# Attention's first batch: rounded query and key rows sent within SBUF instead of by way of DRAM

## The chip, the cores and the metric

One Trainium2 chip, one core of it. The time is the device time of one execution in microseconds (us). PE is TensorE, DVE VectorE, ACT ScalarE, POOL GpSimd, SP (SyncE) the queue that issues most transfers. SBUF is the memory on the core, of 128 partitions; PSUM holds matmul results; DRAM is the chip's large memory.

## The reference, cut to what matters

The program is a chain of six residual layers over x of shape (8, 512, 128). The change touches the second, an attention with 16 heads of 8 elements and rotary position coding:

```
def _L0_attn_ref(x, w_qkv, w_out, b_out):
    qkv = (x @ w_qkv).reshape(b, t, 3, N_HEADS, D_HEAD)
    q, k, v = ...                                   # each (b, 16, 512, 8)
    q = q * cos + rotate_half(q) * sin              # the same for k
    scores = einsum('bhqd,bhkd->bhqk', q, k) / sqrt(D_HEAD)
    out = einsum('bhqk,bhkd->bhqd', softmax(scores), v)
    return out.transpose(...).reshape(b, t, d) @ w_out + b_out

x = x + 0.5 * _L0_ffn_ref(_layernorm(x), ...)       # experts, top 2 of 8
x = x + _L0_attn_ref(_layernorm(x), ...)            # the layer of the change
x = x + 0.5 * _L0_ffn_ref(_layernorm(x), ...)       # experts again
x = x + 0.5 * _L1_ffn_ref(...); x = x + _L1_attn_ref(...); x = x + 0.5 * _L1_ffn_ref(...)
```

## The kernel before

Three stages follow one another: the sorting and the experts of the first layer (up to about 192 us), the attention with the second expert layer's routing (`heads_stage`, from 192 to some 740 us with the experts' tiles behind it), and the tail with the last three layers. Each engine's program is written out by hand; semaphores order them.

`heads_stage` runs over the 8 batches. An `iteration(t)` has 64 steps `k`; in the iteration of batch u (`now`) the scores of batch u are made, the maxima of batch u + 1 from its middle on (`maximum_in`), and at the steps that `USUAL` or, for the first two iterations, `FIRST` names, the transpose (`XT`), the query products (`Q`, and `QR` with the rotated weights) and the key products (`K`, `KR`) of batch u + 2 (`ahead`), and the values (`V`) of batch u + 1 (`nxt`). For batch 0 all this happens in the iterations -2 and -1: in -2 its query and key products, in -1 the values and the first 16 of its 32 maxima (`LAG`), beside the products of batch 1. This stretch, from the first maximum matmul to the first score matmul, is called the lead phase below.

A query or key block has 128 rows, 16 heads by 8 elements; head pairs lie so that partitions 0 to 63 hold the even heads (par 0) and 64 to 127 the odd ones (par 1). Rope is DVE's product with cos (L1371) and with sin (L1375), POOL's sum `rotated` (L1011), ACT's cast `hi` to a rounded format (L1332) and POOL's rest `lo` = rotated - hi (L1013). The matmuls of maxima (L1108) and scores (L1089) want for each head 32 rows, four groups of 8: hi, lo, hi, lo for the queries (`qx`), hi, lo, lo, hi for the keys (`kx`), and a row more (`MAX_ROW`) for the negated maximum. A matmul result has element d of 8 head slots in 8 neighbouring partitions, and `qx` wants it as one partition with 8 slots of 512. This move of 64 partitions by 2 KB to 8 partitions by 16 KB goes by way of DRAM: `spill` writes hi, lo (and hi again for the keys) to `spilled`, and `expand(at, q)` reads back a quarter of the slots, 16 partitions by 4 KB at a time, and fills the row of the maximum (L936) with two small transfers. `expanded[par][q]` tells PE that a quarter has landed; the 16 maxima of the lead phase need quarters 0 and 1.

For batch 0, SP spills par 0 and ACT spills par 1 (`send_first`, at the start of ACT's iteration -1, ahead of its copy of the values); both then wait for all spills. SP reads the queries' quarters 0 and 1 back, ACT the keys' quarters 0 and 1, and SP later quarters 2 and 3.

In POOL's iteration -1 the order is: rope of batch 1's queries, the second half of the gathers for batch 2 (L2445), rope of its keys. DVE takes these gathers at step 18 (L2461). SP's order in iteration -1 is spill, expand of quarters 0 to 3, load for batch 3 (L2430), store of the combined batch 2 (L941), then `place_max` of batch 0 (L901), for which the first score matmul waits.

Of the kernel before, what the change touches and what calls it, by code (L numbers as in the profile page):

```python
# [18 lines left out]
P = 128  # L19
# [716 lines left out]
def heads_stage(nc, name, src, whole_src, dst, const, w, r, slots, w_route, r_next, slots_next, down, split_w):  # L736
# [18 lines left out]
    COUNT, NORM, BACK, PROJECT, ROUTE_XT, LOGITS = 1, (7, 10, 13, 16), 21, 24, 38, 41  # L755
    USUAL = dict(V=28, XT=45, Q=48, QR=51, K=56, KR=59, TURN=(54, 4, 19, 35))
    FIRST = {-2: dict(V=None, XT=1, Q=3, QR=5, K=7, KR=9, TURN=(None,) * 4),
             -1: dict(V=0, XT=0, Q=0, QR=3, K=10, KR=13, TURN=(18,) + (None,) * 3)}
    POSITIONS, GATES, CHOICE = (2, 4, 6), (9, 12, 15), (42, 44, 46, 47, 50, 53, 54)
    EARLY_TILES, EARLY_UNITS = 8 * (B - 2) - 7, B - 2  # L760
    LIST = 57
# [5 lines left out]
    with ExitStack() as ctx:  # L767
# [23 lines left out]
        value_ps = ps("value_ps", [P, T])  # L791
        names = ("xt_copied qk_done cos_done sin_done rope_done hi_done lo_done v_done v_copied "
                 "max_done row_max_done m_turned m_negated score_done exp_done value_done ot_copied "
                 "turned inv_done o_done back_done back_copied project_done set_up k_filled q_filled")
        (xt_copied, qk_done, cos_done, sin_done, rope_done, hi_done, lo_done, v_done, v_copied,
         max_done, row_max_done, m_turned, m_negated, score_done, exp_done, value_done, ot_copied,
         turned, inv_done, o_done, back_done, back_copied, project_done, set_up, k_filled, q_filled) = [sem(n) for n in names.split()]
        set_done = [sem(f"set_done{k}") for k in range(2)]
        res_loaded = [sem(f"res_loaded{k}") for k in range(2)]
        res_done = [sem(f"res_done{k}") for k in range(2)]  # L800
# [46 lines left out]
        def product_ps(at, which):  # L847

            if at.u or which == 0:
                return misc_ps[:]  # L850
            return ring_ps[which // 2][:, which % 2, :]

        def rows(buf, head):
            at = 64 * (head % 2)
# [39 lines left out]
        with nc.Block(no_gpsimd_drain=True) as block:  # L894
            @block.sync
            def _(sp):
# [7 lines left out]
                def spill(at):  # L904


                    for n in range(2):
                        sp.wait_ge(lo_done, at.u * 2 + n + 1)

                        for q in range(4):  # L910
                            sp.wait_ge(expanded[at.par][q], EXPANDS * at.pair)
                        for part, source in enumerate((hi[n], lo[n], hi[n])[:2 + n]):
                            for par in range(2 if at.u else 1):
                                sp.dma_start(spilled[at.par, n, par, part].rearrange("d s t -> (d s) t"),
                                             source[64 * par:64 * par + 64, :].bitcast(F32)).then_inc(spill_done[at.par], 16)

                def expand(at, q):
                    if at.u == 0:

                        sp.wait_ge(q_filled, 32)  # L920
                    slots = slice(2 * q, 2 * q + 2)
                    for n, wide in ((0, qx), (1, kx)):
                        if n and at.u == 0 and q < 2:
                            continue
                        for par in range(2):
                            for pair in range(2):
                                to = 64 * par + 2 * DH * pair
                                start = pair if n else 0
                                sp.dma_start(wide[at.par][to:to + 2 * DH, slots, :].bitcast(F32),
                                             spilled[at.par, n, par, start:start + 2, :, slots, :]  # L930
                                             .rearrange("l d s t -> (l d) s t")).then_inc(expanded[at.par][q], 16)

                    sp.wait_ge(k_filled, 1)
                    for par in range(2):
                        row = 64 * par + MAX_ROW
                        sp.dma_start(qx[at.par][row:row + 1, slots, :].bitcast(F32),  # L936
                                     kx[0][MAX_ROW + 1:MAX_ROW + 2, 0:2, :].bitcast(F32)).then_inc(expanded[at.par][q], 16)

                def keep(at):
                    sp.wait_ge(norm.combined[at.par], at.pair + 1)  # L940
                    sp.dma_start(src_v[at.u], norm.x[at.par][:]).then_inc(kept[at.par], 16)  # L941

                def iteration(t):
                    if at := t.after(1):
                        spill(at)
                    if at := t.after(0):
                        place_max(at, 1)
                    if at := t.after(1):
                        sp.wait_ge(spill_done[at.par], SPILLS * (at.pair + 1))

                        if prev := t.after(-1):
                            sp.wait_ge(score_done, (prev.u + 1) * PAIRS)
                        expand(at, 0)
                        expand(at, 1)
                    if at := t.after(0):
                        place_max(at, 2)
                    if t.u == B - 1:

                        sp.wait_ge(score_done, (B - 1) * PAIRS)
                        for n, wide in enumerate((qx, kx)):  # L960
                            sp.dma_start(wide[0][:].bitcast(F32), split_w[n]).then_inc(split_loaded, 16)
                    if t.u == B:

                        for par in range(2):
                            sp.wait_ge(norm.combined[par], B // 2)
                        for n in range(ASKED):
                            experts.load(sp, n)
                    if at := t.after(1):
                        expand(at, 2)
                        expand(at, 3)  # L970
                    if at := t.after(-1):
                        sp.wait_ge(y_done[at.par], at.pair + 1)
                        sp.dma_start(dst_v[at.u], y[at.par][:]).then_inc(y_stored[at.par], 16)
                    if at := t.after(0):

                        sp.wait_ge(y_done[at.par], at.pair)
                        sp.wait_ge(kept[at.par], 16 * (at.pair + 1))
                        sp.dma_start(res[at.par][:], src_v[at.u]).then_inc(res_loaded[at.par], 16)
                        place_max(at, 3)
                    if at := t.after(4):  # L980
                        norm.load(sp, at)
                    if at := t.after(3):
                        if at.u != 1:
                            keep(at)
                        if at.u == 2:
                            keep(t.after(2))
                    if t.u == -3:

                        sp.wait_ge(set_up, 1)
                        for low in range(2):  # L990
                            row = 64 * low + MAX_ROW
                            sp.dma_start(qx[1][row:row + 32, :, :].bitcast(F32),
                                         qx[0][row:row + 32, :, :].bitcast(F32)).then_inc(q_filled, 16)
                    if at := t.after(1):
                        place_max(at, 0)
# [257 lines left out]

            @block.scalar
            def _(act):
                def send_first():

                    for n in range(2):
                        act.wait_ge(lo_done, n + 1)
                        for part, source in enumerate((hi[n], lo[n], hi[n])[:2 + n]):  # L1260
                            act.dma_start(spilled[0, n, 1, part].rearrange("d s t -> (d s) t"),
                                          source[64:P, :].bitcast(F32)).then_inc(spill_done[0], 16)
                    act.wait_ge(spill_done[0], SPILLS)
                    for q in range(2):
                        slots = slice(2 * q, 2 * q + 2)
                        for par in range(2):
                            for pair in range(2):
                                to = 64 * par + 2 * DH * pair
                                act.dma_start(kx[0][to:to + 2 * DH, slots, :].bitcast(F32),
                                              spilled[0, 1, par, pair:pair + 2, :, slots, :]  # L1270
                                              .rearrange("l d s t -> (l d) s t")).then_inc(expanded[0][q], 16)

                def iteration(t):
                    past, prev, now, nxt, ahead = [t.after(n) for n in range(-2, 3)]
                    V, XT, Q, QR, K, KR, TURN = steps(t)
                    if nxt and nxt.u == 0:
                        send_first()
                    for k in range(STEPS):
                        if now and k % 2:
                            n = k // 2  # L1280
# [46 lines left out]
                        for n, at_step in ((0, QR + 4), (1, KR + 4)):  # L1327
                            if ahead and k == at_step:
                                act.wait_ge(rope_done, ahead.u * 2 + n + 1)

                                act.wait_ge(spill_done[1 - ahead.par], SPILLS * (ahead.pair + ahead.par))
                                nc.scalar.copy(hi[n][:], rotated[:]).then_inc(hi_done, 1)  # L1332
                        for n in tile_steps(t, k):
                            if n == -2:

# [1241 lines left out]
```

## Time and profile before

| | us |
|---|---|
| median of 3 runs | 1104.81 |
| lowest, highest | 1101.73, 1108.93 |
| the profiled execution | 1106.68 |
| its span in the profile | 1104.9 |
| PE, DVE, ACT, POOL busy | 865.4, 787.5, 577.6, 387.5 |
| mean granted clock of TensorE | 0.92 of full |

The profile shows one execution. The span runs from its first to its last record; the time of the execution is 1.8 us longer. Busy times of the engines overlap.

### The profile page before, as it was taken

How to read it: one execution, taken by the hardware profiler on the slowest of the kernel's cores; microseconds unless marked ns; L12 is line 12 of the kernel's file. 1: busy time of each engine (PE TensorE's matmuls, PEld its weight loads, DVE VectorE, ACT ScalarE, POOL GpSimd, SP SyncE). 2: the span in 40 equal slices, each digit the busy share in tenths (PEclk: the TensorE clock that was granted, in tenths of full speed). 3: DMA queues.
4: the chain of work that ended last, by engine and by line, in shares of the span. 5: the costliest groups of instructions: out<-in, count | busy, mean ns of one | idle time of the engine just before them, and what ended most of it. 6: DMA issues, size and time to landing. Idle time of an engine off the chain costs nothing. (4 is left out here: it accounts for less than half of the span.)

```text
span 1104.9 us, 18968 instructions
## 1 busy us (share of the span) xinstructions
PE 865.4 (78%) x5072; PEld 491.6 (44%) x5072; DVE 787.5 (71%) x2174; ACT 577.6 (52%) x1138; POOL 387.5 (35%) x441
## 2 busy tenths in 40 slices
PE   3369897346889889888889888887899647699666
PEld 3258786112323333333333333346778524367433
DVE  5776753657879897988887888635766579577553
ACT  1236666502666665656665666653445235445365
POOL 2777300645341261613230412114665411111032
PEclk9999999565999998999998999868999968999899
DMA  8535432464324251514142320412333144211143
GB/s 256 122 108 173 134 123 73 112 147 112 107 66 119 49 146 29 146 52 113 51 108 59 86 80 17 177 45 60 87 88 86 50 133 124 69 47 48 48 120 90
DMA packets 128129, 106.60 MB, mean 96 GB/s; under 512 B 22752, under 2 KB 111328, under 8 KB 127712
## 3 DMA queue, kind: packets, MB, share of 16 engines
q1 hardware_dynamic: 118928, 86.81, 28.7%
q0 software_dynamic: 8448, 17.45, 4.9%
q10 hardware_dynamic: 656, 1.18, 0.5%
q8 instruction: 45, 0.74, 0.3%
q14 instruction: 52, 0.43, 0.1%
HBM read 58.55 MB, written 45.25 MB: 94 GB/s over the span
## 5 line engine op out<-in xcount | busy, mean ns | idle before, releaser
L1364 DVE TENSOR_REDUCE heads_row_max<-heads_ring_ps 128x2 f32<-128x1024 f32 x256 | 311.3, 1222 | 70.8 <-PE heads_ring_ps L1108 70.0
L1286 ACT ACTIVATE heads_prob<-heads_ring_ps 128x1024 f32<-128x1024 f32 x256 | 257.4, 1023 | 163.4 <-PE heads_ring_ps L1089 161.9
L1077 PE MATMUL heads_value_ps<-heads_prob,heads_vx 128*32 128x512 f32 x1024 | 147.3, 649 | 5.0 <-ACT heads_prob L1286 4.8
L1108 PE MATMUL heads_ring_ps<-heads_kx,heads_qx 64*128 64x512 f32 x512 | 115.6, 452 | 34.7 <-ACT heads_prob L1286 30.0
L1089 PE MATMUL heads_ring_ps<-heads_qx,heads_kx 64*128 64x512 f32 x512 | 129.0, 505 | 9.0 <-DVE heads_row_max L1364 7.3
L1089 PEld LDWEIGHTS heads_ring_ps<-heads_qx,heads_kx 64*128 64x128 f32 x512 | 50.1, 195 | 143.1 <-issue 85.1
L1551 POOL DMA_INDIRECT moe_b_sorted_x<-route_xn,route_at_now x64 | 61.9, 968 | 101.0 <-DVE route_at_now L1689 83.2
L2445 POOL DMA_INDIRECT heads_result<-moe_a_sorted_y,moe_a_tables_back x64 | 61.7, 964 | 88.8 <-POOLq L2506 70.3
L1108 PEld LDWEIGHTS heads_ring_ps<-heads_kx,heads_qx 64*128 64x128 f32 x512 | 51.7, 198 | 69.7 <-ACT heads_prob L1286 38.5
L2244 POOL DMA_INDIRECT moe_b_sorted_y<-heads_before,moe_b_expert_place x72 | 69.0, 959 | 36.7 <-issue 26.6
L1928 POOL DMA_INDIRECT moe_a_sorted_x<-sort_xn,moe_a_tables_at x64 | 63.4, 991 | 28.7 <-issue 18.6
L2299 ACT ACTIVATE heads_x<-heads_ring_ps 128x256 f32<-128x256 f32 x72 | 27.6, 383 | 69.2 <-PE heads_ring_ps L2264 69.1
L1011 POOL TENSOR_TENSOR heads_rotated<-heads_by_cos,heads_by_sin 128x512 f32<-128x512 f32 x16 | 20.6, 1285 | 115.9 <-DVE heads_by_sin L1375 115.8
L2401 DVE TENSOR_TENSOR sort_tile_h<-sort_tile_silu,sort_up_ps 128x256 f32<-128x256 f32 x72 | 30.3, 420 | 39.9 <-ACT sort_tile_silu L2299 38.7
L2287 PE MATMUL heads_ring_ps<-experts_down,heads_xn 128*128 x288 | 50.0, 298 | 9.0 <-DVE heads_before L2348 7.3
L2318 DVE TENSOR_TENSOR heads_x<-heads_x,heads_ring_ps 128x256 f32<-128x256 f32 x72 | 30.2, 419 | 29.6 <-ACT heads_x L2299 26.6
L2287 PEld LDWEIGHTS heads_ring_ps<-experts_down,heads_xn 128*128 128x128 f32 x288 | 39.0, 196 | 16.7 <-issue 14.6
L2299 ACT ACTIVATE sort_tile_silu<-sort_up_ps 128x256 f32<-128x256 f32 x72 | 27.6, 384 | 34.5 <-PE sort_up_ps L2264 33.6
L2287 PE MATMUL sort_y_ps<-experts_down,sort_tile_ht 128*128 x288 | 44.8, 278 | 0.6 <-ACT sort_tile_y L2391 0.6
L1077 PEld LDWEIGHTS heads_value_ps<-heads_prob,heads_vx 128*32 128x32 f32 x1024 | 20.7, 111 | 39.6 <-issue 28.2
L2287 PEld LDWEIGHTS sort_y_ps<-experts_down,sort_tile_ht 128*128 128x128 f32 x288 | 37.8, 191 | 1.1 <-issue 0.7
L2262 PE MATMUL sort_up_ps<-sort_hi,sort_tile_hi 128*128 x72 | 35.2, 489 | 2.8 <-DVE sort_tile_lo L2406 2.8
(348 smaller groups left out, 1821.2 us busy)
## 6 DMA issues: line engine op xcount, KB each, us to landing
heads_qx<-heads_spilled SPq DMA_DIRECT2D x128, 64.0 KB, 2.3
heads_kx<-heads_spilled SPq DMA_DIRECT2D x120, 64.0 KB, 2.3
heads_spilled<-heads_hi SPq DMA_DIRECT2D x45, 128.0 KB
heads_result<-moe_b_sorted_x SPq DMA_DIRECT2D x72, 66.0 KB, 1.8
sort_tile_x<-moe_a_sorted_x SPq DMA_DIRECT2D x72, 64.0 KB, 1.8
moe_a_sorted_y<-sort_tile_y SPq DMA_DIRECT2D x36, 128.0 KB, 1.9
ffn_a_result<-moe_b_sorted_y SPq DMA_DIRECT2D x8, 512.0 KB, 4.1
heads_spilled<-heads_lo SPq DMA_DIRECT2D x30, 128.0 KB
```

What stands on the lines that cost most here:

```text
L1077: last = nc.tensor.matmul(value_ps[32 * j:32 * j + 32, :], vx[at.par][:, c, 4 * g + j, :], prob[2 * (s % 2) + j // 2][:, j % 2, :], start= ...
L1089: last = nc.tensor.matmul(ring_ps[score_turn(at, n) % 3][:, low, :], rows(kx[at.par], head)[:, c * P:(c + 1) * P], rows(qx[at.par], head), ...
L1108: last = nc.tensor.matmul(ring_ps[max_turn(at, n) % 3][:, low, :], rows(qx[at.par], head)[:, tile * P:(tile + 1) * P], rows(kx[at.par], he ...
L1286: nc.scalar.activation(prob[n % 4][:], ring_ps[score_turn(now, n) % 3][:], ACT.Exp, scale=float(DH) ** -0.5).then_inc(exp_done, 1)
L1364: nc.vector.tensor_reduce(row_max[:, q, :, slot % 2, tile], ring_ps[max_turn(at, n) % 3][:], AX_X, ALU.max).then_inc(row_max_done, 1)
L1551: nc.gpsimd.indirect_dma_start(slots["x"], bass.IndirectOffsetOnAxis(ap=w["at_now"][par][:, i, j:j + 1], axis=0), w["xn"][par][:, i, :], N ...
L1928: self.nc.gpsimd.indirect_dma_start(self.slots["x"], bass.IndirectOffsetOnAxis(ap=self.r["at"][:, n, j:j + 1], axis=0), self.xn[n // NT][: ...
L2244: self.nc.gpsimd.indirect_dma_start(self.slots["y"], bass.IndirectOffsetOnAxis(ap=self.place[at.par][:, 0:1], axis=0), self.y[at.par], Non ...
L2262: nc.tensor.matmul(self.up_ps[k], self.hi[k], self.w["hi"][:, one, :], start=True, stop=False)
L2287: last = nc.tensor.matmul(self.y_ps, self.ht[at.par % 2][:, c, :], self.w["down"][:, bass.ds(expert * 2 + c, 1), :], start=(c == 0), stop= ...
L2299: nc.scalar.activation(self.silu[at.par % 2], self.up_ps[at.par % 2][:, 0:HID], ACT.Silu).then_inc(self.silu_done, 1)
L2445: self.nc.gpsimd.indirect_dma_start(self.result[at.par][:, i, j, :], None, self.slots["y"], bass.IndirectOffsetOnAxis(ap=self.r["back"][:, ...
```

## The change

`send_first` becomes a helper used by both SP and ACT. It copies one rounded half (64 partitions of hi or lo, 128 KB) straight to a group of 8 partitions of `qx[0]` or `kx[0]`, all 8 slots at once. SP sends par 0 and ACT par 1: 8 transfers each, 16 in all, on one semaphore `first_sent`. ACT's sends stand in its iteration -2, right behind the casts. SP first fills the rows of the maximum for all four quarters (8 small transfers), sends, waits for all 16 transfers, and then raises the four `expanded` semaphores and `spill_done` to the values that the others wait for. `spill` and `expand` are no longer called for batch 0, and quarters 2 and 3 need nothing more. In iteration -1 the steps of batch 1 move: XT from 0 to 1, Q from 0 to 3, QR from 3 to 5, K from 10 to 11, KR from 13 to 14. At equal steps PE takes a maximum ahead of XT or Q.

```diff
-             -1: dict(V=0, XT=0, Q=0, QR=3, K=10, KR=13, TURN=(18,) + (None,) * 3)}
+             -1: dict(V=0, XT=1, Q=3, QR=5, K=11, KR=14, TURN=(18,) + (None,) * 3)}
...
+        def send_first(engine, n, par, part):
+
+            source = (hi if part == "hi" else lo)[n][64 * par:64 * par + 64, :].bitcast(F32)
+            wide = (kx if n else qx)[0]
+            for group, held in enumerate(("hi", "lo", "lo", "hi") if n else ("hi", "lo", "hi", "lo")):
+                if held == part:
+                    to = 64 * par + DH * group
+                    engine.dma_start(wide[to:to + DH, :, :].bitcast(F32), source).then_inc(first_sent, 16)
...
+                def send_batch_0():
+
+                    sp.wait_ge(q_filled, 32)
+                    for q in range(4):
+                        place_rows(0, q)
+                    for n in range(2):
+                        sp.wait_ge(hi_done, n + 1)
+                        send_first(sp, n, 0, "hi")
+                        sp.wait_ge(lo_done, n + 1)
+                        send_first(sp, n, 0, "lo")
+                    sp.wait_ge(first_sent, 16 * 16)
+                    for q in range(4):
+                        sp.sem_inc(expanded[0][q], EXPANDS - 2 * 16)
+                    sp.sem_inc(spill_done[0], SPILLS)
...
                 def iteration(t):
-                    if at := t.after(1):
+                    if t.u == -1:
+                        send_batch_0()
+                    if (at := t.after(1)) and at.u:
                         spill(at)
...
-                def send_first():
-
-                    for n in range(2):
-                        act.wait_ge(lo_done, n + 1)
...
-                    if nxt and nxt.u == 0:
-                        send_first()
...
                                 nc.scalar.copy(hi[n][:], rotated[:]).then_inc(hi_done, 1)
+                                if ahead.u == 0:
+                                    act.wait_ge(hi_done, n + 1)
+                                    send_first(act, n, 1, "hi")
+                                    act.wait_ge(lo_done, n + 1)
+                                    send_first(act, n, 1, "lo")
```

`place_rows(which, q)` is the last part of the old `expand`, the two small transfers of L936, made a function of its own; `expand` calls it for the other batches.

## Rows read from the trace of the kernel before

**Rows 1.** Stretches: length, busy time of PE, PEld, DVE, ACT, POOL; clock, DMA share, GB/s.
```profile
219.00:237.00 18.00, 4.73 (x16) 2.59 (x18) 7.97 (x22) 1.79 (x3) 9.09 (x9) 0.67 0.72 154
237.00:262.00 25.00, 15.33 (x43) 5.62 (x41) 23.09 (x32) 2.69 (x4) 8.95 (x8) 0.57 0.31 85
262.00:700.00 438.00, 383.73 (x2374) 150.03 (x2370) 370.82 (x656) 276.15 (x348) 139.69 (x143) 0.96 0.33 87
```
**Rows 2.** Timeline of SP's queue: start us, duration us, what it issues.
```profile
206.89 1.28 SPq L992 DMA_DIRECT2D heads_qx<-heads_qx  x2
...
220.33 0.49 SPq L914 DMA_DIRECT2D heads_spilled<-heads_hi  x1
...
224.98 0.60 SPq L914 DMA_DIRECT2D heads_spilled<-heads_hi  x1
...
230.00 1.19 SPq L936 DMA_DIRECT2D heads_qx<-heads_kx  x2
```
**Rows 3.** Timeline of ACT and of its queue.
```profile
218.34 0.62 ACT L1332 CAST heads_hi<-heads_rotated 128x512 fp32r<-128x512 f32 x1 [5.94 <-POOL heads_rotated L1011]
221.87 0.62 ACT L1332 CAST heads_hi<-heads_rotated 128x512 fp32r<-128x512 f32 x1 [2.91 <-POOL heads_rotated L1011]
...
228.23 3.70 ACTq L1269 DMA_DIRECT2D heads_kx<-heads_spilled  x8
231.97 0.58 ACT L1311 COPY heads_vx<-heads_misc_ps 128x512 f32<-128x512 f32 x1 [9.48 <-issue]
```
**Rows 4.** Timeline of POOL.
```profile
222.56 1.26 POOL L1013 TENSOR_TENSOR heads_lo<-heads_rotated,heads_hi 128x512 fp32r<-128x512 f32 x1 [0.73 <-ACT heads_hi L1332]
...
245.62 0.97 POOL L2445 DMA_INDIRECT heads_result<-moe_a_sorted_y,moe_a_tables_back  x1 [0.15 <-issue]
...
249.39 0.94 POOL L2445 DMA_INDIRECT heads_result<-moe_a_sorted_y,moe_a_tables_back  x1 [0.30 <-issue]
```
**Rows 5.** Timeline of PE.
```profile
232.60 1.11 PE L110 MATMUL heads_misc_ps<-ident,heads_xn 128*128 128x128 f32 x4 [11.69 <-ACT heads_vx L1311]
234.39 2.07 PE L1120 MATMUL heads_misc_ps<-heads_xt,heads_qk 128*128 128x512 f32 x2 [0.67 <-ACT heads_xt L1326]
236.62 1.22 PE L1108 MATMUL heads_ring_ps<-heads_kx,heads_qx 64*128 64x512 f32 x4 [0.15 <-DMA heads_qx<-heads_kx]
...
261.30 0.80 PE L1089 MATMUL heads_ring_ps<-heads_qx,heads_kx 64*128 64x512 f32 x2 [1.76 <-DMA heads_qx<-heads_neg_max]
```
**Rows 6.** Timeline of DVE.
```profile
237.45 1.23 DVE L1364 TENSOR_REDUCE heads_row_max<-heads_ring_ps 128x2 f32<-128x1024 f32 x1 [8.83 <-PE heads_ring_ps L1108]
...
241.44 0.69 DVE L1375 TENSOR_TENSOR heads_by_sin<-heads_misc_ps,heads_sin 128x512 f32<-128x512 f32 x1 [1.03 <-PE heads_misc_ps L1120]
...
251.97 0.61 DVE L2461 SCALAR_TENSOR_TENSOR heads_before<-heads_result,moe_a_tables_gate,heads_before 128x128 f32<-128x128 f32 x2 [0.29 <-DMA heads_result<-moe_a_sorted_y,moe_a_tables_back]
```
**Rows 7.** Issues to landing (median us), and the DMA share in 40 slices of 220.0:223.6.
```profile
heads_qx<-heads_spilled SPq DMA_DIRECT2D x128, 64.0 KB, 2.3
heads_qx<-heads_qx SPq DMA_DIRECT2D x2, 512.0 KB, 6.1
...
DMA  0000000000000000679899477979862004696989
```
**Rows 8.** Packets of the stretch 258.3:260.9.
```profile
DMA packets 1088, 0.53 MB, mean 205 GB/s; under 512 B 48, under 2 KB 1088, under 8 KB 1088
```
**Rows 9.** Four stretches as in rows 1, and POOL's queue within 229:237.
```profile
208.60:212.80 4.20, 1.47 (x5) 1.07 (x6) 2.67 (x7) 0.58 (x1) 3.40 (x4) 0.50 1.09 254
...
229.00:237.00 8.00, 3.57 (x8) 1.63 (x10) 0.00 (x0) 1.17 (x2) 2.76 (x3) 0.50 1.02 182
...
q0 software_dynamic: 128, 0.26, 17.1%
...
284.80:295.00 10.20, 8.87 (x59) 3.49 (x57) 9.41 (x18) 7.43 (x9) 1.24 (x2) 1.00 0.41 111
...
700.00:708.00 8.00, 7.02 (x45) 2.23 (x45) 4.78 (x15) 5.56 (x8) 1.24 (x2) 1.00 0.99 370
```

More of the change, by code:

```diff
@@ L793, in heads_stage @@
                  "max_done row_max_done m_turned m_negated score_done exp_done value_done ot_copied "
-                 "turned inv_done o_done back_done back_copied project_done set_up k_filled q_filled")
+                 "turned inv_done o_done back_done back_copied project_done set_up k_filled q_filled first_sent")
         (xt_copied, qk_done, cos_done, sin_done, rope_done, hi_done, lo_done, v_done, v_copied,
          max_done, row_max_done, m_turned, m_negated, score_done, exp_done, value_done, ot_copied,
-         turned, inv_done, o_done, back_done, back_copied, project_done, set_up, k_filled, q_filled) = [sem(n) for n in names.split()]
+         turned, inv_done, o_done, back_done, back_copied, project_done, set_up, k_filled, q_filled, first_sent) = [sem(n) for n in names.split()]
         set_done = [sem(f"set_done{k}") for k in range(2)]
@@ L912, in spill @@
                         for part, source in enumerate((hi[n], lo[n], hi[n])[:2 + n]):
-                            for par in range(2 if at.u else 1):
+                            for par in range(2):
                                 sp.dma_start(spilled[at.par, n, par, part].rearrange("d s t -> (d s) t"),
                                              source[64 * par:64 * par + 64, :].bitcast(F32)).then_inc(spill_done[at.par], 16)
+                def send_batch_0():
[11 more added lines that the diff above has]
+                    sp.sem_inc(spill_done[0], SPILLS)
                 def expand(at, q):
-                    if at.u == 0:
-                        sp.wait_ge(q_filled, 32)
                     slots = slice(2 * q, 2 * q + 2)
                     for n, wide in ((0, qx), (1, kx)):
-                        if n and at.u == 0 and q < 2:
-                            continue
                         for par in range(2):
@@ L931, in expand, with place_rows @@
                                              .rearrange("l d s t -> (l d) s t")).then_inc(expanded[at.par][q], 16)
+                    place_rows(at.par, q)
+                def place_rows(which, q):
                     sp.wait_ge(k_filled, 1)
@@ L935, in expand @@
                         row = 64 * par + MAX_ROW
-                        sp.dma_start(qx[at.par][row:row + 1, slots, :].bitcast(F32),
-                                     kx[0][MAX_ROW + 1:MAX_ROW + 2, 0:2, :].bitcast(F32)).then_inc(expanded[at.par][q], 16)
+                        sp.dma_start(qx[which][row:row + 1, 2 * q:2 * q + 2, :].bitcast(F32),
+                                     kx[0][MAX_ROW + 1:MAX_ROW + 2, 0:2, :].bitcast(F32)).then_inc(expanded[which][q], 16)
                 def keep(at):
@@ L947, in iteration @@
                         place_max(at, 1)
-                    if at := t.after(1):
+                    if (at := t.after(1)) and at.u:
                         sp.wait_ge(spill_done[at.par], SPILLS * (at.pair + 1))
@@ L967, in iteration @@
                             experts.load(sp, n)
-                    if at := t.after(1):
+                    if (at := t.after(1)) and at.u:
                         expand(at, 2)
@@ L1255, in _ @@
             def _(act):
-                def send_first():
-                    for n in range(2):
-                        act.wait_ge(lo_done, n + 1)
[L1260 to L1271, printed above, removed]
                 def iteration(t):
```

## The prediction, made before the changed kernel was run

> **What bounds the kernel now.** I read four views, in this order. The table of stretches says where the engines are short of work: from 262 to 700 us, while the batches pass through attention, PE is busy 384 of 438 us and DVE 371, so that part goes by the two engines' work. In the 18 us from 219 to 237 PE is busy 4.7 us and DVE 8.0; it is the one hole of this stage, and it is the hole that the change touches [rows 1]. The five timelines by engine say what the hole is made of. Batch 0's rounded query rows are ready at 218.96 (hi, cast on ACT) and 220.3 (lo, subtracted on POOL, for which SyncE waits), its key rows at 222.49 and 223.82 [rows 2 to 4]. SyncE spills its half to DRAM from 220.33 to 225.58 and ACT its own half, the reads back begin at 228.23, and SyncE's issues for the first quarter of the heads end at 231.19 [rows 2, 3]. ACT does not come to the copy of the values until 231.97, for it stood in the sending; PE transposes batch 1 at 232.60, multiplies at 234.39 and starts the first maximum at 236.62 [rows 3, 5]. The reads back of that quarter had then just landed: PE's idle time before it ends on a DMA, after 0.15 us. Call this start T; T is 236.62. DVE's first reduction of a maximum follows at 237.45, after 8.83 us without work [rows 6]. Then comes the lead phase, 16 maxima with other work between them, up to the first score matmul at 261.30, which is T + 24.7 [rows 5]. It is DVE's: 23.1 of 25 us busy [rows 1]. The fourth view, the transfers' part of the page and of chosen stretches, gives their prices [rows 7 to 9].
>
> The end of the kernel moves with T and with the length of the lead phase, since nothing behind 262 us has room to swallow a shift: both engines are near their work there. The sum is made for these two.
>
> **The change, part by part.** *Removed:* 10 spills, the wait for them, 32 reads back in quarters. The first quarter needed 8 of the reads, 0.5 MB; the other quarters came while the maxima ran. *Added:* 16 transfers of 128 KB within SBUF, 2.10 MB, and PE may not start until all of them have landed (the wait for 16 x 16, then five semaphore instructions, 0.3 us by my estimate). The first maximum now waits for 2.1 MB instead of for 1.3 MB written and 0.5 MB read.
>
> *Issue.* Each queue issues 8 transfers, at 0.5 to 0.6 us each by the spills' rows [rows 2]. They start with hi of the queries at 218.96, instead of behind lo at 220.33, and the last goes out at about 225.0 (223.82, and two issues of 0.6). In the stretch from 220.0 to 223.6 the DMA engines wake in the 17th of 40 slices, at 221.4, 1.1 us behind the first spill's issue [rows 7]; so I take 220.1 for the first bytes. SyncE now issues the 8 small row fills ahead of that: they wait for the two 512 KB copies, the second issued near 207.5 and 6.1 us from landing (the median), so until about 214, and 8 issues of 0.6 us end at 218.8 [rows 2, 7]. They cost nothing as long as those copies land by then; a microsecond later and SyncE's half starts that much later, behind which only its own queue stands. On ACT, hi and lo of the queries take 219.0 to 221.5, before the key cast, which came at 221.87 [rows 3]; they are hidden by that 0.4 us. Behind the sends on ACT stands only the copy of the values, at 225.0 instead of 231.97.
>
> *Draining, the disputed price.* How many of the 16 DMA engines does such a transfer use? The stretch from 258.3 to 260.9 holds two 256 KB stores and two 4 KB placements whose source is 8 partitions. Its 1088 packets are 2 x 512 and 2 x 8 of data and 48 under 512 B, the end marks: 2 x 16 and 2 x 8. So I read that the placements ran on 8 engines each, and the stores on 16 [rows 8]. The new transfers go from 64 partitions to 8; I take 8 engines for them. Rates per busy engine (GB/s over 16 times the share): the copies within SBUF over 32 partitions 254 / (16 x 1.09) = 14.6; the reads back with two queues at once over 16 partitions each 182 / (16 x 1.02) = 11.2; the loads over 128 partitions 370 / (16 x 0.99) = 23.4 [rows 9]. Nearest in kind is the first (within SBUF), nearest in shape the second (narrow, two queues). On 8 engines they give 117 and 89 GB/s, 17.9 and 23.5 us for 2.10 MB. I take the middle, 20.7 us. The queue always holds work: by 221.5 half the bytes are issued, enough for 10 us, and the other half is out by 225. So the data end at 220.1 + 20.7 = 240.8, and with 0.3 us T is 241.1, between 238.3 and 243.9. That is 4.5 us later than now (1.7 to 7.3).
>
> The SBUF page of the Trainium skill (SBUF — State Buffer, "Door 1: The DMA port swizzle") says that a transfer's bandwidth goes by how many of 16 ports its partitions reach, and 8 neighbouring partitions reach two. An estimate from its 435 GB/s is 54 GB/s for each queue, 109 for the two, and 19.3 us, whatever the number of engines; the sum would be +6.5 us instead of +7.9. By that page the wide loads should be faster than the narrower copies, and they are: 23.4 against 14.6 GB/s an engine.
>
> *Order.* Batch 1's transpose and query product stood ahead of the first maximum; they ran in PE's wait for the rows and cost nothing. Now they stand behind the first and the second maximum, and that cover is gone. From T on: maximum to T + 0.6, transpose to T + 1.8, product from T + 2.4 (1.79 behind the transpose's start) to T + 4.5, DVE's product with cos 0.69, the rotated product 2.07, so that the product with sin starts at T + 7.5. Now it starts at 241.44, T + 4.8 [rows 5, 6]. POOL's rope hangs on it, and behind rope stand the second half of batch 2's gathers, in program order: 245.62 for the first gather, 249.39 for the last [rows 4], and DVE takes the result at 251.97 with 0.29 us of waiting for exactly that [rows 6]. There is no slack, so the combine moves by 2.7 us against T. The rotated key product moves one step back too, behind which PE's next maximum and DVE wait: about 0.7 us more (2.07 for the product, 0.8 from maximum to reduction, less a reduction of 1.23 and what overlaps). Behind the combine SyncE stores its result, then places the negated maximum, for which the first score waits (1.76 us) [rows 5]: that chain is unchanged. So the lead phase is 3.4 us longer; the bounds are 0 (other reductions fill the gaps) and 5 (both gaps whole, and the gathers a little later).
>
> *Sum:* +4.5 and +3.4 make +7.9 us. The profiled execution took 1106.68 us for its span of 1104.9; with the change 1114.6. The median of the three runs is 1104.81, 1.9 us below that execution, so in those terms 1112.7. SyncE is freed at 241 instead of 245, so batch 3's load goes 4 us earlier; nobody waits for it.
>
> **The rivals.** *Fast transfers.* The 8 engines run at the 23.4 GB/s of the wide loads: 11.2 us, T = 231.6. Or all 16 take part at 14.6: 9.0 us, T about 229.4. Or issue alone limits: the last issue at 225.0 plus 2.3 us to landing and 0.3, T = 227.6 [rows 7]. With 3.4 us of longer lead phase that is -1.6 to -5.6; price -4, 1101. For it speaks that no byte passes DRAM; against it speak the 8 end marks [rows 8] and that both nearest rows stay below 15 [rows 9]. The DMA page of the Trainium skill (DMA: Bandwidth & Descriptors, "Anatomy of one DMA") fits a transfer with 2.0 us and its bytes at 436 GB/s; an estimate by that is 6.8 us for all, and it would bring this rival.
> *Narrow targets.* What limits is not engines but partitions written at once. The reads back of both queues had 32 in flight at 182 GB/s, of which POOL's gathers were 0.26 MB in 8 us, 33 GB/s: 4.7 GB/s each. The sends have 16 in flight: 75 GB/s, 28 us, T = 248.4, +11.8 + 3.4 = +15, 1120. By the copies (254 GB/s over 64) it is 64 GB/s, 33 us and +20. It decides against the change by more than 1% from 88 GB/s down (23.8 us, T = 244.2). For it: the same reads back from one queue run at 111 / (16 x 0.41) = 16.9 GB/s an engine, and at 11.2 where two queues meet [rows 9]. Against: in that stretch the share is 1.02 of all 16 engines, so the engines may have been what ran out, not the partitions.
> *The order costs nothing.* T as in the forecast, but DVE's gaps are filled: +4.5, 1109.
> The change is only in batch 0, so "it does not do what it says" would be that the wait for all 16 hides any gain: that is the forecast.
>
> **Chances.** Forecast 0.55 (its own range 1106 to 1117, from 1.7 with no longer lead phase to 7.3 with 5), fast transfers 0.17, narrow targets 0.16, order free 0.12. A measurement of this kernel can tell about 1%, 11 us, from no change. Faster by more needs T below 222 and has 0.02; slower by more is the narrow rival with the tail of the forecast, 0.16 + 0.10 = 0.26; the rest, 0.72, is within 1%. The range reaches to the fast rival and over the nearer half of the narrow one: 1099 to 1122.
>
> **What the changed profile would show.** First maximum at 238 to 244, not at 228 to 231. The DMA share near 0.5 (8 of 16) and some 100 GB/s from 220 to 240, with 72 packets for each send (64 and 8 end marks), not 80. ACT's copy of the values at about 225. The sin product of batch 1 some 7.5 us behind the first maximum, and DVE's first combine waiting for the gathers. The first score 28 us behind T. I would be wrong if the share is near 1 with over 150 GB/s, if the rows land by 231, or if a queue with 2.1 MB before it stalls the issuing engine so long that the key cast, and so the last sends, come after the backlog has run dry (past 230).

## The result, and the profile after

The changed kernel takes 1113.81 us (median of 12 runs, 1109.04 to 1123.56), the kernel before 1107.58 (12 runs, 1096.63 to 1110.14). The ratio is 1.0085, 95% interval [1.0053, 1.0116]: slower by 9.4 us, with 5.9 and 12.8 as bounds. The two medians by themselves lie 6.2 us apart (1.0056), near the lower bound, so the size is known only roughly. 7.9 us were forecast. Here and below, ratios and intervals leave out runs over 1.5% above the fastest of their kernel: one of e4's ten, two of e6's twelve, and one of the kernel before beside e5 and e6. The first profiled execution has a span of 1113.4 us.

The timelines of the changed kernel by engine, in the order SyncE, ACT, POOL, PE, DVE (start us, duration us; the line numbers are those of the changed kernel):

```profile
216.11 4.95 SPq L959 DMA_DIRECT2D heads_qx<-heads_kx  x8
221.10 1.49 SPq L860 DMA_DIRECT2D heads_qx<-heads_hi  x2
...
226.68 1.31 SPq L860 DMA_DIRECT2D heads_kx<-heads_lo  x2
...
219.52 0.62 ACT L1338 CAST heads_hi<-heads_rotated 128x512 fp32r<-128x512 f32 x1 [5.62 <-POOL heads_rotated L1036]
220.17 1.90 ACTq L860 DMA_DIRECT2D heads_qx<-heads_hi  x2
...
224.35 0.62 ACT L1338 CAST heads_hi<-heads_rotated 128x512 fp32r<-128x512 f32 x1 [4.21 <-issue]
...
227.68 0.59 ACT L1317 COPY heads_vx<-heads_misc_ps 128x512 f32<-128x512 f32 x1 [2.71 <-issue]
...
263.99 0.95 POOL L2456 DMA_INDIRECT heads_result<-moe_a_sorted_y,moe_a_tables_back  x1 [0.30 <-issue]
...
248.53 0.79 PE L1133 MATMUL heads_ring_ps<-heads_kx,heads_qx 64*128 64x512 f32 x2 [26.43 <-SPq L938]
...
275.88 0.79 PE L1114 MATMUL heads_ring_ps<-heads_qx,heads_kx 64*128 64x512 f32 x2 [1.70 <-DMA heads_qx<-heads_neg_max]
...
256.01 0.69 DVE L1386 TENSOR_TENSOR heads_by_sin<-heads_misc_ps,heads_sin 128x512 f32<-128x512 f32 x1 [0.90 <-PE heads_misc_ps L1145]
...
266.58 0.61 DVE L2472 SCALAR_TENSOR_TENSOR heads_before<-heads_result,moe_a_tables_gate,heads_before 128x128 f32<-128x128 f32 x2 [0.32 <-DMA heads_result<-moe_a_sorted_y,moe_a_tables_back]
```

This execution was 1.2 us late already when the queries' hi cast ended (220.14, before 218.96 [rows 3]), so distances are what to compare. From the end of that cast to the first maximum matmul it is 28.4 us; before it was 17.7 [rows 3, 5]. From the first maximum to the first score it is 27.35; before it was 24.7 [rows 5]. PE's wait of 26.43 us ends on SyncE, that is on the wait for all 16 transfers.

The transfers, in stretches of the changed kernel: the whole of the sends with its two queues, then ten microseconds while the queries go and ten while the keys go, each with its queues (packets, MB, share of 16 engines).

```profile
221.00:248.00 27.00, 1.09 (x8) 0.90 (x8) 6.08 (x20) 1.20 (x2) 8.29 (x9) 0.55 0.52 88
...
q1 hardware_dynamic: 640, 1.06, 24.9%
q10 hardware_dynamic: 576, 1.05, 23.1%
...
223.00:233.00 10.00, 0.00 (x0) 0.00 (x0) 4.08 (x18) 1.20 (x2) 6.44 (x8) 0.54 0.58 74
...
q1 hardware_dynamic: 201, 0.36, 31.4%
q10 hardware_dynamic: 153, 0.28, 22.5%
...
236.00:246.00 10.00, 0.00 (x0) 0.00 (x0) 0.00 (x0) 0.00 (x0) 0.00 (x0) 0.50 0.53 115
...
q10 hardware_dynamic: 278, 0.51, 24.3%
q1 hardware_dynamic: 279, 0.51, 24.0%
```

ACT's queue has 576 packets, 8 x 72, that is 64 of data and 8 end marks for each send. Both queues together keep 0.48 of 16 engines busy, near the half that 8 engines are. The sends run at 64 GB/s while the queries go (0.64 MB in 10 us, both queues together) and at 102 while the keys go.

### The profile page after: what moved, and what is told of

Read it like the earlier page. It is cut to its first block and busy times, and to the rows that moved or that the text cites. A ratio compares the mean times of both kernels' runs of the same rounds, so it can differ in the third digit from the quotient of the medians.

```text
span 1113.4 us, 18943 instructions
## 1 busy us (share of the span) xinstructions
PE 860.5 (77%) x5072; PEld 491.7 (44%) x5072; DVE 787.3 (71%) x2174; ACT 578.2 (52%) x1138; POOL 387.9 (35%) x441
## 3 DMA queue, kind: packets, MB, share of 16 engines
q10 hardware_dynamic: 576, 1.05, 0.6%
## 5 line engine op out<-in xcount | busy, mean ns | idle before, releaser
L1102 PE MATMUL heads_value_ps<-heads_prob,heads_vx 128*32 128x512 f32 x1024 | 141.9, 627 | 6.0 <-ACT heads_prob L1292 5.9
L2298 PEld LDWEIGHTS heads_ring_ps<-experts_down,heads_xn 128*128 128x128 f32 x288 | 38.5, 194 | 16.8 <-issue 16.3
```

The lines of the kernel that those rows point to most:

```text
L1102: last = nc.tensor.matmul(value_ps[32 * j:32 * j + 32, :], vx[at.par][:, c, 4 * g + j, :], prob[2 * (s % 2) + j // 2][:, j % 2, :], start= ...
L2298: last = nc.tensor.matmul(self.y_ps, self.ht[at.par % 2][:, c, :], self.w["down"][:, bass.ds(expert * 2 + c, 1), :], start=(c == 0), stop= ...
```

## The experiments

Two distances are given for each: A, from the end of the queries' hi cast to the first maximum matmul, and L, from there to the first score matmul (the lead phase). Before: 17.7 and 24.7. Changed: 28.4 and 27.35.

**e1: what the sends write.** A group's 8 partitions are put 4 apart instead of side by side; queries and keys alike, so the sums are the same.

```diff
-                    to = 64 * par + DH * group
-                    engine.dma_start(wide[to:to + DH, :, :].bitcast(F32), source).then_inc(first_sent, 16)
+                    engine.dma_start(wide[64 * par + group:64 * par + PARTS * DH:PARTS, :, :].bitcast(F32), source).then_inc(first_sent, 16)
```

> The changed kernel, but each send writes 8 partitions that lie 4 apart (partition = 4 x element + group) instead of 8 neighbours; the matmuls get the same sums in another order of rows. Bytes, packets, number of transfers and queues are the same. Theory (what limits the sends is how many ports of SBUF the partitions being written reach): the two queues together stop being limited by it, and the time from the end of the first hi cast to the first maximum matmul falls from 28.4 us to 14 to 19, near the pace of 8 engines at 24 GB/s; the share of the DMA engines stays near 0.5 or lower while the GB/s rise from 62 and 113 to 150 or more. Rival (8 engines at 11 to 15 GB/s each are the limit, wherever they write): nothing moves, 25 to 30 us, 80 to 115 GB/s. The kernel's time under the first: some 10 us below the changed kernel, 0.99 to 1.00 of the kernel before; under the rival 1.008.

A is 14.8, L 26.4. The stretch of the sends with its queues, and PE's first maximum (the cast ended at 219.74):

```profile
221.00:234.00 13.00, 0.95 (x8) 0.75 (x7) 5.68 (x20) 1.20 (x2) 7.92 (x9) 0.70 0.55 181
...
q10 hardware_dynamic: 576, 1.05, 24.4%
q1 hardware_dynamic: 608, 1.05, 23.4%
...
234.51 0.79 PE L1132 MATMUL heads_ring_ps<-heads_kx,heads_qx 64*128 64x512 f32 x2 [12.56 <-SPq L937]
```

The same 576 packets and the same share, 0.48, and half the time: 2.10 MB in 13 us instead of 27. A busy engine moves 21 GB/s (2.10 MB over 13 us x 0.478 x 16) instead of 10. The time is 0.999 of the kernel before, [0.996, 1.002]. Only the partitions written differ, so the limit was not the 8 engines but the writing to 8 neighbouring partitions; the rival falls.

**e2: one queue.** SyncE issues all 16 sends, par 0 and par 1 in turn; ACT's are gone.

```diff
                         send_first(sp, n, 0, "hi")
+                        send_first(sp, n, 1, "hi")
                         sp.wait_ge(lo_done, n + 1)
                         send_first(sp, n, 0, "lo")
+                        send_first(sp, n, 1, "lo")
```

> The changed kernel, but SyncE issues all 16 sends, ACT none. Theory of the ports: one queue works on one transfer at a time, so only two ports are written at once, some 55 to 65 GB/s all the time, 33 to 38 us of transfer, and 36 to 42 us from hi cast to the first maximum. Rival (the limit lies in the 8 engines): the same 80 to 115 GB/s as with two queues, 26 to 30 us. A third reading, that two queues disturb each other: over 115 GB/s and under 26 us.

A is 36.9 (cast end 220.25), and the single run took 1132.17 us. Its stretch, its queue, its first maximum:

```profile
221.00:257.00 36.00, 1.16 (x8) 0.97 (x8) 7.26 (x20) 1.10 (x2) 8.41 (x9) 0.54 0.51 66
...
q1 hardware_dynamic: 1189, 2.10, 47.2%
...
257.13 0.80 PE L1135 MATMUL heads_ring_ps<-heads_kx,heads_qx 64*128 64x512 f32 x2 [34.92 <-SPq L940]
```

The share is again 0.47, now for 58 GB/s (2.10 MB in 36 us). Its DMA share falls to nothing at 255.1, so from first bytes near 222.0 (1.1 us behind the first issue) it is 33 us and 63 GB/s. I read from this that one queue works on one group of 8 partitions at a time, and that this is what such a group takes. That one queue by itself can do no more is ruled out by e1, where each of the two moved 1.05 MB in 13 us, 81 GB/s. The SBUF page of the Trainium skill (SBUF — State Buffer, "Door 1: The DMA port swizzle") counts the ports that the partitions reach: 8 neighbours reach two of 16, for which an estimate from its figures is 54 GB/s, and 8 partitions 4 apart reach eight. Both runs agree with it in direction; the measured 58 to 63 GB/s is 7 to 17% above the estimate.

**e3 and e4: the order of batch 1's steps.** e3 is the changed kernel with the old steps, e4 the kernel before with the new ones.

```diff
-             -1: dict(V=0, XT=1, Q=3, QR=5, K=11, KR=14, TURN=(18,) + (None,) * 3)}
+             -1: dict(V=0, XT=0, Q=0, QR=3, K=10, KR=13, TURN=(18,) + (None,) * 3)}
```

> The changed kernel with the steps of batch 1 in iteration -1 as they were (XT=0, Q=0, QR=3, K=10, KR=13). Theory (the new order takes batch 1's transpose and products out of the wait for the rows): from the first maximum matmul to the first score matmul 24.5 to 25 us instead of 27.35, and the kernel some 2.7 us faster than the changed one. Rival (the order costs nothing by itself; the lead phase grew because of the late rows or a slow clock): 27 us stays.

> The kernel before, by way of DRAM, with the changed kernel's steps for batch 1 in iteration -1 (XT=1, Q=3, QR=5, K=11, KR=14). Theory: the first maximum matmul comes somewhat earlier than before, at most 1 us, as PE is no longer busy with the query product when the rows land; from it to the first score 27 to 28 us instead of 24.7; the sum is 2 to 3 us slower than before, 1.002. Rival (the order costs nothing): 24.7 us stays, or the earlier first maximum pays for it, and the time is that of before.

First maximum and first score of e3, then of e4:

```profile
246.12 1.22 PE L1133 MATMUL heads_ring_ps<-heads_kx,heads_qx 64*128 64x512 f32 x4 [13.37 <-SPq L938]
...
270.73 0.80 PE L1114 MATMUL heads_ring_ps<-heads_qx,heads_kx 64*128 64x512 f32 x2 [1.69 <-DMA heads_qx<-heads_neg_max]
```

```profile
236.89 0.79 PE L1108 MATMUL heads_ring_ps<-heads_kx,heads_qx 64*128 64x512 f32 x2 [16.72 <-DMA heads_qx<-heads_kx]
...
263.78 0.79 PE L1089 MATMUL heads_ring_ps<-heads_qx,heads_kx 64*128 64x512 f32 x2 [1.76 <-DMA heads_qx<-heads_neg_max]
```

L is 24.6 with the old steps and 26.9 with the new ones, whichever way the rows take: 2.7 us between e3 and the changed kernel, 2.2 between e4 and the kernel before. In the other profiles L is 24.6 to 24.7 with the old steps (e5, e6, e8) and 26.3 to 26.7 with the new ones (e1, e2, e7, e9, e10), so the order costs 1.7 to 2.7 us of the lead phase. The end times are too coarse for it: e3 1.0111 [1.0059, 1.0163], where some 1.006 was expected, e4 0.999 [0.9949, 1.0031], where 1.002 was. So the size stands on the profiles alone. A is 26.9 in e3 (cast end 219.18), so its A and L together are 9.2 us longer than before, which would be 1.0083: the 1.0111 of its four runs is above that and above the expectation, and no faster than the changed kernel's 1.0085, but both lie inside its interval. A is 18.7 in e4 (cast end 218.21), where the first maximum should have come up to 1 us earlier than before and did not.

**e5: both mends.** The edits of e1 and e3 together.

> Both mends together: sends within SBUF to 8 partitions that lie 4 apart, and the old steps for batch 1 in iteration -1. From the end of the first hi cast to the first maximum matmul 14.5 to 15.5 us (before 17.7), from there to the first score 24.6; so the first score comes 2.5 to 3 us earlier than in the kernel before, and the time is 0.997 of it. Rival (the lead phase is not what the end hangs on; the shift is swallowed later): 1.000, whatever the first score does.

```profile
234.35 1.22 PE L1132 MATMUL heads_ring_ps<-heads_kx,heads_qx 64*128 64x512 f32 x4 [1.23 <-SPq L937]
...
258.97 0.80 PE L1113 MATMUL heads_ring_ps<-heads_qx,heads_kx 64*128 64x512 f32 x2 [1.70 <-DMA heads_qx<-heads_neg_max]
```

A is 15.7 (cast end 218.65), just above the 15.5 expected, L 24.6. The time is 0.9946 of the kernel before, [0.9917, 0.9975], over 12 runs: faster than both kernels. That is 6.0 us [2.8, 9.2], while the first score comes only 2.0 us earlier behind the cast than in the first profile of the kernel before, and 3.2 earlier than in its second: the path explains the lower end of the gain, and the rest stays open. The idle time before PE's first maximum is 1.23 us, since the transpose and the query product fill the wait again.

**e6: by way of DRAM, but early.** The kernel before with the change's other edits: spills behind the casts on both queues, the row fills ahead of them, and ACT's reads behind its copy of the values. ACT's part of the diff:

```diff
-                    if nxt and nxt.u == 0:
-                        send_first()
...
                                 nc.scalar.copy(hi[n][:], rotated[:]).then_inc(hi_done, 1)
+                                if ahead.u == 0:
+                                    act.wait_ge(hi_done, n + 1)
+                                    for part in range(0, 2 + n, 2):
+                                        spill_half(n, part, hi[n])
+                                    act.wait_ge(lo_done, n + 1)
+                                    spill_half(n, 1, lo[n])
...
                             nc.scalar.copy(vx[nxt.par][:, :, :, 0:DH], ...).then_inc(v_copied, 1)
+                            if nxt.u == 0:
+                                read_keys(0)
...
                             nc.scalar.copy(xt[:], misc_ps[:]).then_inc(xt_copied, 1)
+                            if nxt and nxt.u == 0:
+                                read_keys(1)
```

> The kernel before, by way of DRAM with its steps, but with the other edits of the change: ACT spills its half in iteration -2 right behind the casts, hi is spilled on both queues without waiting for lo, the rows of the maximum for batch 0 are filled ahead of that by SyncE, and ACT copies the values before it reads the keys' quarters 0 and 1 back. It tells whether the change's good part is leaving out DRAM or sending early. Theory (it is the early issue and the free ACT that can be won, DRAM is no slower than SBUF): hi cast to first maximum 13 to 15 us, lead phase 24.7, first score 3 to 4.5 us earlier than before, 0.996. Rival (the way through DRAM is what costs, as the change supposes): 16.5 us or more to the first maximum, and within 1 us of the kernel before.

```profile
234.68 1.22 PE L1126 MATMUL heads_ring_ps<-heads_kx,heads_qx 64*128 64x512 f32 x4 [1.50 <-DMA heads_kx<-heads_spilled]
...
259.36 0.80 PE L1107 MATMUL heads_ring_ps<-heads_qx,heads_kx 64*128 64x512 f32 x2 [1.77 <-DMA heads_qx<-heads_neg_max]
```

A is 15.1 (cast end 219.55), L 24.7; the time is 0.9952, [0.9911, 0.9994]. Within the noise that is as good as e5, with every byte through DRAM. Over all runs the medians are 1102.57 and 1106.85, 0.9961, so the gain in time is only just clear of noise. A lies just outside the 13 to 15 that were expected, and below the rival's 16.5; the first score comes 2.5 us earlier behind the cast, where 3 to 4.5 were expected. What was won in this hole came from e6's edits together, the early issue, the early row fills and an ACT that copies the values first, and not from leaving out DRAM; which of them gives how much was not taken apart.

**e7 and e8: both kernels profiled again.**

> The changed kernel once more, for its profile. In the first profile the last batch's scores ran at TensorE's full clock and in the profile of before at half, which hid 8 us of the delay. Theory (the clock there is a matter of the single execution): from the load of the split weights to the first scatter of the second expert layer about 55 us as in the other profiles, instead of 46.9, and a span nearer to before + 14 than + 8.5. Rival (the later start shifts the clock and gives 8 us back every time): 47 us again. The sends: 27 to 29 us from hi cast to first maximum, 50 to 75 GB/s while the queries go and 100 to 120 while the keys go.

> The kernel before once more, for its profile: 17.5 to 18 us from hi cast to the first maximum, 24.7 to the first score; from the load of the split weights to the first scatter 55 us if the slow clock there is usual for it, 47 if it falls this way or that.

First maximum and first score of the changed kernel's second profile, then of the second of the kernel before (the casts ended at 219.44 and 219.25):

```profile
247.59 0.80 PE L1133 MATMUL heads_ring_ps<-heads_kx,heads_qx 64*128 64x512 f32 x2 [26.20 <-SPq L938]
...
274.31 0.80 PE L1114 MATMUL heads_ring_ps<-heads_qx,heads_kx 64*128 64x512 f32 x2 [1.70 <-DMA heads_qx<-heads_neg_max]
```

```profile
238.08 1.22 PE L1108 MATMUL heads_ring_ps<-heads_kx,heads_qx 64*128 64x512 f32 x4 [1.31 <-DMA heads_qx<-heads_kx]
...
262.78 0.79 PE L1089 MATMUL heads_ring_ps<-heads_qx,heads_kx 64*128 64x512 f32 x2 [1.77 <-DMA heads_qx<-heads_neg_max]
```

A is 28.2 and 18.8 in that pair, L 26.7 and 24.7. The 18.8 is a miss, 17.5 to 18 were expected: A of one and the same kernel varies by 1 us.

The stretch from the load of the split weights to the first scatter of the second expert layer, in the changed kernel's first profile, in its second, and in the first of the kernel before (length; the last three columns are clock, DMA share, GB/s):

```profile
710.40:757.30 46.90, 37.98 (x263) 19.50 (x256) 27.52 (x108) 30.93 (x53) 10.32 (x12) 1.00 0.40 135
```

```profile
709.30:764.50 55.20, 47.65 (x262) 21.88 (x255) 27.31 (x108) 30.94 (x53) 10.26 (x12) 0.75 0.34 115
```

```profile
694.30:749.60 55.30, 47.74 (x263) 21.93 (x256) 26.92 (x108) 31.03 (x53) 10.25 (x11) 0.75 0.34 115
```

The same work takes 46.9 us at the full clock (1.00, 2.4 GHz) and 55.2 with part of it at half (mean 0.75). The kernel before had 55.1 in its second profile as well. The spans of the two first profiles differ by 8.5 us, 8.4 less than they would without this; those of the second pair, 1115.6 and 1098.8, differ by 16.8. Of these, 11.5 us are there at the first score, and 5.0 more come between it and the load of the split weights (435.0 against 430.0 us), in steps that the change does not touch; why is not shown. The rival, that a later start gives 8 us back each time, falls: e7, e2, e3, e9 and e10 all start late and take 55.0 to 55.3 us there. The one other profile at the full clock is e5's, with an early start and 46.8 us, which points to the single execution.

**e9 and e10: why the queries go slower than the keys.** In the changed kernel the two queues take turns while the queries go. Queue rows of 223:224, 225:226 and 240:241:

```profile
q1 hardware_dynamic: 28, 0.05, 48.5%
q10 hardware_dynamic: 1, 0.00, 0.2%
...
q10 hardware_dynamic: 29, 0.06, 43.2%
q1 hardware_dynamic: 8, 0.01, 6.2%
...
q10 hardware_dynamic: 35, 0.07, 29.1%
q1 hardware_dynamic: 36, 0.06, 25.4%
```

In the first microsecond SyncE's queue has the engines to itself, in the second ACT's, in the third both. In turns, mostly one group of 8 partitions is written, as in e2, and the 64 GB/s are e2's pace (58 to 63). e9 exchanges the group patterns of queries and keys; e10 puts SyncE's row fills behind its sends.

```diff
-            for group, held in enumerate(("hi", "lo", "lo", "hi") if n else ("hi", "lo", "hi", "lo")):
+            for group, held in enumerate(("hi", "lo", "hi", "lo") if n else ("hi", "lo", "lo", "hi")):
```

```diff
-                    sp.wait_ge(q_filled, 32)
-                    for q in range(4):
-                        place_rows(0, q)
                     for n in range(2):
...
+                    sp.wait_ge(q_filled, 32)
+                    for q in range(4):
+                        place_rows(0, q)
                     sp.wait_ge(first_sent, 16 * 16)
```

> The changed kernel with the two group patterns exchanged: queries hi, lo, lo, hi and keys hi, lo, hi, lo; the same four products are summed. In both profiles of the changed kernel the queries' sends go at some 60 to 65 GB/s, the two queues in turns of a transfer each, and the keys' at some 100 to 115, both queues at once. Theory (the distance between the groups that a queue writes one after the other decides whether the queues fall into turns): the slow half is now the keys. Rival (it is the start: the queues set out a microsecond apart and keep turns until their backlog changes; or something else at that time): the queries stay slow, 27 to 29 us from hi cast to first maximum as before.

> The changed kernel with SyncE's 8 row fills behind its sends instead of ahead of them, so that SyncE and ACT begin to send within 0.2 us of each other instead of 0.9. Theory (the offset at the start is what makes the queues take turns of whole transfers): both queues move at once from the start, 100 GB/s or more, 20 to 23 us from hi cast to the first maximum. Rival (the turns come whatever the start): 26 to 28 us; then SyncE's earlier start is worth at most 1 us, as its queue has work all the time.

A is 27.3 in e9 and 27.2 in e10, whose two queues now issue their first sends within 0.01 us of each other (217.13 and 217.14). In e9 the queries still go at 69 GB/s and the keys at 102. e10's stretch 222:232 still moves at the slow pace (q1 with some row fills, then q10):

```profile
q1 hardware_dynamic: 321, 0.38, 28.5%
q10 hardware_dynamic: 184, 0.34, 25.8%
```

Both of my theories fall. Neither the distance of the groups nor the offset of the start makes the turns; both kernels still begin slow and end fast. What does make them stays open. One reading that no run tests: each send is 72 packets on 8 engines, 9 for each engine, and if every engine takes its turns by such lots, the queues alternate as long as the 8 engines keep step and mix once they have lost it.

## Why the prediction came out as it did

*Point by point.* The transfers ran on 8 engines with 8 end marks, as read from the two small placements [rows 8]: right, 576 packets. The wait for all 16 sets the first maximum: right. The sends start with hi and the issue is hidden: nearly. SyncE's fills end at 221.06, as its first send at 221.10 shows, 1 us behind the cast: the cover was forecast to the edge and was short by 1 us. On ACT the first two issues took 1.90 us and not 1.0 to 1.2, so the key cast came at 224.35, 4.8 us behind the query cast instead of 3.5 [rows 3], with "issue" as its releaser. That did not reach the end, as the backlog lasted. The values were copied at 227.68, not 225.0, and nobody waited.

*The step that failed* is the draining. I took 20.7 us, midway between the times by the rates of the two nearest rows, 117 and 89 GB/s on 8 engines. The last bytes land near 246.8, as the DMA share of 245:249 in 40 slices shows:

```profile
DMA  7184464384375362210000000000000000000000
```

With first bytes near 221.3 (1.1 us behind ACT's first issue) that is 25.5 us and 82 GB/s, below my lower end. The step from there to the first maximum is 1.7 us and not 0.3. So A grew by 10.7 us in the first pair of profiles and by 9.3 in the second, where 4.5 were forecast and 7.3 was the upper bound. What I had mis-read is the kind of limit. I scaled by busy engines; what counts is which partitions are being written. The keys' half ran at 102 GB/s, near the 109 of the prediction's estimate from the Trainium skill's SBUF page (SBUF — State Buffer, "Door 1: The DMA port swizzle"); the queries' half ran at 64, while the queues took turns, which the prediction had not thought of. The rival of the narrow targets named the right resource and priced it by the number of partitions, 75 GB/s and 28 us of draining: it was nearer the measured drain than the forecast was, but its rule is wrong, for in e1 the same number of partitions took twice the rate. The fast transfers fall as well. The estimate of 6.8 us that the prediction takes from the DMA page of the Trainium skill (DMA: Bandwidth & Descriptors, "Anatomy of one DMA") rests on a fit that stands there for transfers issued by GpSimd; these come from SyncE and ACT and took 25.5 us, 13 with the partitions spread.

*The order* was priced at 3.4 us and cost 2.0 (second pair) to 2.7. In the first profile the chain is as forecast to the tenth: the sin product starts at T + 7.5 (256.01 - 248.53), DVE takes the gathers at T + 18.05, with 0.32 us of waiting for exactly them, 2.7 us later against T than before [rows 6]. The 0.7 us for the key product behind it did not arise. In the six other profiles with the new order the sin product starts at T + 6.2 to T + 7.0 and the combine at T + 16.8 to T + 17.6; in three of them (e2, e9, e10) the combine waits for no gathers, and L is still 1.7 to 2.0 us longer than before. So the moved cover is shown as the cause, and the wait for the gathers is its last link in four of seven profiles. The rival that the order is free falls by the lead phases of e3 and e4; e4's time, 0.999, does not show it.

*The sum.* From hi cast to first score the change costs 13.4 us in the first pair and 11.3 in the second, and 9.4 [5.9, 12.8] in the runs. That the forecast of 7.9 lies inside that interval is in good part luck: by the distances it was 3.4 to 5.5 us too low. The way to the first maximum was 5 to 6 us too cheap, the lead phase 0.7 to 1.4 too dear, and the runs gave 9.4 where the distances say 11.3 and 13.4; 11.3 is inside their interval, 13.4 is not, and why they gave less is not shown. That single executions differ by 8 us at one place, by the clock, is why the sum is judged by the distances and not by the two spans.

## What to carry to other kernels

Before a transfer within SBUF replaces one through DRAM, look at which partitions it writes: from two queues, groups of 8 neighbours took 82 GB/s and groups of 8 partitions four apart 162, with the same engines and packets; where the order of rows is free, as in a sum over the contracted dimension, spread them. Ask next whether the gain hoped for lies in the path or in the time of issue: here the early issue with the old path did as well as the mended new path. And when work that stood in a wait is moved behind it, count it twice, for itself and for what other engines have queued behind it in program order.

## What the runs showed of the hardware that was not expected

Two queues that write to different halves of SBUF on the same 8 engines took turns, each about as long as one transfer, for some 12 us (64 GB/s), and then ran side by side (102 GB/s), in five profiles (both of the changed kernel, e3, e9 and e10); neither the start's offset nor the groups' distance changed it. A busy share of 0.5 for 8 engines says nothing of their pace: it was 0.47 to 0.48 at 58 (e2), at 78 (the changed kernel, 2.11 MB over 27 us) and at 162 GB/s (e1).
